# A graph aggregation with two matmul precisions: group 0 gets the other groups' column split, a redrawn start, and GpSimd additions paced by VectorE

## Chip, cores and metric

The kernel runs on one core of one Trainium2 chip. The metric is the device time of one execution in microseconds (us). The profiled execution took 795.22 us, of which 793.4 us are the span from its first to its last instruction.

## What is computed

```
h   = relu(layernorm(x))                 # x: 8192 x 128, float32, eps 1e-5
deg = adj.sum(axis=0)                    # adj: 8192 x 8192, float32
out = x + (adj.T @ h) * (1/deg)[:, None] # 1/deg is taken as 0 where it is infinite
```

`adj` is 256 MiB and is read once, so each piece of it passes through every engine once.

## The kernel before, in words

`adj` is cut into 4 groups `g` of 2048 columns, and each group into 64 tiles of 128 rows. One tile of one group is a unit: 1 MiB, one DMA, one of the `RAW = 6` slots of `adj_raw`. A group is written as `HEAD = 4` units (`i = None`) and then `ITERS = 10` iterations `i` of six units `k`, mostly in a hardware loop. Unit (i, k) of group 0 is tile 4 + 6i + k, so iteration 2 begins with unit 16, iteration 8 with unit 52, and group 1 with unit 64.

A unit's 16 blocks of 128 columns are of two kinds. The first `SPLIT[g]` blocks are split: ScalarE rounds them to fp32r (`adj_hi`, L354), VectorE subtracts to get the rest (`adj_lo`, L534), and TensorE makes three products of 512-column pieces (L729) with `h_fixed`, the rounded `h` and its rest (ScalarE, L359). The other `WHOLE[g]` blocks are multiplied in float32 as weights, with `h` and a column of ones as moving data (L705); the ones give their degree. The degrees of the split blocks are summed by GpSimd for the first `POOL_BLOCKS[g]` blocks, SBUF to SBUF (`deg_pool`, L278), and by VectorE for the rest, with the running sum in PSUM (L552).

`adj_hi`, `adj_lo` and `h_fixed` are rings of `RING = 3`, so ScalarE and VectorE can be at most three units ahead of TensorE (`wait_back(..., multiplied, ..., RING)`). SyncE issues a unit's DMA when TensorE, VectorE and GpSimd are all done with the unit six back.

`h` is made during group 0, in chunks of 6 tiles. In iteration `i`, ScalarE sums the rows of chunk i+2 (`sum_rows`, L323), VectorE turns them into `neg_mean` (`negative_mean(i + 2)`, L513), ScalarE sums squares (L331), VectorE makes `var_eps` one iteration later (`variance(i + 1)`, L518), GpSimd makes `rstd` by a power and `shift = neg_mean * rstd` (`chunk_scale(i + 1)`, L285 and L288), ScalarE normalises (L340) and rounds (L346), and VectorE makes the rest of `h` (`chunk_h_lo(i + 1)`, L524). There is a single buffer each for `neg_mean`, `var_eps`, `rstd` and `shift`, so `negative_mean(i + 2)` waits until `chunk_scale(i + 1)` has read the mean before it:

```
def negative_mean(i):
    wait_scale(dve, sums_ready, i - 2)
    wait_scale(dve, shift_ready, i - 1)
```

Each engine's order is the order of its program; no planner is at work. Before the change, GpSimd's additions of group 0 wait for the DMA of their unit alone; those of groups 1 to 3 also wait for VectorE's degree addition of the unit before. After each group VectorE finishes its output during the next group's first 22 units (`finish_during`).

Of the kernel before, what the change touches and what calls it, by code (L numbers as in the profile page):

```python
# [29 lines left out]
def build_gnn_kernel(nc: bass.Bass, x: bass.AP, adj: bass.AP, out: bass.AP):  # L30
# [6 lines left out]
    SPLIT = (10, 12, 12, 12)  # L37
# [7 lines left out]
    POOL_BLOCKS = (2, 4, 4, 4)  # L45
# [31 lines left out]
    with ExitStack() as ctx:  # L77
# [58 lines left out]
        head_var_ready = sem("head_var_ready")  # L136
        stats_ready = sem("stats_ready")
# [47 lines left out]

        def whole_bank_sums(g):
            return sums[:, WHOLE_BANK0:WHOLE_BANK0 + WHOLE_BANKS, 0:PER_BANK[g] * SUM_W]
# [14 lines left out]
        def _(sp):  # L202
# [21 lines left out]
            reload(0, None, 1, 3)  # L224
            load_x(2)
            reload(0, None, 3, HEAD)
            reload(0, 0, 0, RAW // 2)
            load_x(3)
            reload(0, 0, RAW // 2, RAW)
            reload(0, 1, 0, RAW)  # L230
            for n, (i0, i1) in enumerate(x_stretches):
                load_x(4 + n)
                with sp.Fori(i0, i1) as i:
                    reload(0, i, 0, RAW)
# [28 lines left out]
        def _(pool):  # L263
            def add_degrees(g, i, k):
                part = deg_pool[:, g % 2, 0:pool_cols(g)]
                adj_cols = adj_raw[:, slot(g, i, k, RAW), 0:pool_cols(g)]
                pool.wait_ge(adj_landed[slot(g, i, k, RAW)], 16 * uses(g, i, k))
                if g > 0:

                    wait_back(pool, deg_added, g, i, k, 1)  # L270
                if i is None and k == 0:
                    if g >= 2:

                        pool.wait_ge(degrees_turned, ROUNDS * (g - 1))
# [22 lines left out]
            pool.wait_ge(head_var_ready, 1)  # L297
            nc.gpsimd.tensor_tensor(rstd[:, 0:HEAD], var_eps[:, 0:HEAD], minus_half[:, 0:HEAD],
                                    ALU.pow).then_inc(head_step, 1)
            for k in range(HEAD):  # L300
                add_degrees(0, None, k)
                if k == 2:
                    chunk_scale(0)
# [15 lines left out]
        def _(act):  # L319
# [17 lines left out]
            def normalise(i):  # L337
                t0, n = chunk_tiles(i)
                for k in range(n):
                    last = nc.scalar.activation(h_all[:, t0 + k, 0:D], x_sb[:, t0 + k, :], ACT.Relu,  # L340
                                                bias=shift[:, k:k + 1], scale=rstd[:, k:k + 1])
                last.then_inc(relu_ready, 1)
# [86 lines left out]


            round_adj(0, None, 0)
            act.wait_ge(relu_ready, 1)
            round_h(None)
            wait_chunk(act, h_ready, None)
            fix_h(0, None, 0)
            for k in range(1, HEAD):
                round_and_fix(0, None, k)
            act.wait_ge(shift_ready, 1)
            normalise(0)
            act.wait_ge(relu_ready, 2)  # L440
            round_h(0)
            act.wait_ge(x_landed[2], 16)
            first_iteration(0, True, True)
            for n, (i0, i1) in enumerate(stretches):
                act.wait_ge(x_landed[3 + n], 16)
                with act.Fori(i0, i1) as i:
                    first_iteration(i, True, True)
# [18 lines left out]
        def _(dve):  # L466
            def head_relu():
                dve.wait_ge(x_landed[0], 16)
                for k in range(HEAD):
                    nc.vector.bn_stats(stats[:, k, :], x_sb[:, k, :]).then_inc(head_step, 1)  # L470
                for k in range(HEAD):
                    dve.wait_ge(head_step, k + 1)
                    nc.vector.bn_aggr(moments[:, k, :], stats[:, k, :]).then_inc(head_step, 1)
                dve.wait_ge(head_step, 2 * HEAD)
                nc.vector.tensor_scalar(var_eps[:, 0:HEAD], moments[:, 0:HEAD, 1], EPS, None,
                                        ALU.add).then_inc(head_var_ready, 1)
                for k in range(HEAD):
                    nc.vector.tensor_scalar(h_all[:, k, 0:D], x_sb[:, k, :], moments[:, k, 0:1],
                                            None, ALU.subtract).then_inc(head_step, 1)

                dve.wait_ge(head_step, 3 * HEAD + 1)
                for k in range(HEAD):
                    last = nc.vector.tensor_scalar(h_all[:, k, 0:D], h_all[:, k, 0:D],
                                                   rstd[:, k:k + 1], 0.0, ALU.mult, ALU.max)
                last.then_inc(relu_ready, 1)
# [35 lines left out]
            def chunk_h_lo(i):  # L521
# [4 lines left out]
                                        h_rounded[:, 0:n, :].bitcast(F32), ALU.subtract).then_inc(h_ready, 1)  # L526

# [109 lines left out]
            head_relu()  # L637
            chunk_h_lo(None)
# [7 lines left out]
            chunk_moments()  # L646
            add_degrees(0, None, 1)
            head_scale(0)
            split_adj(0, None, 2)
            add_degrees(0, None, 2)  # L650
            dve.wait_ge(x_landed[2], 16)
            chunk_stats(1)
            split_adj(0, None, 3)
            dve.wait_ge(stats_ready, 2)
            chunk_moments()
            add_degrees(0, None, 3)
            chunk_h_lo(0)
            head_scale(1)
            first_iteration(0, True, True)
            with dve.Fori(1, ITERS - 2) as i:  # L660
                first_iteration(i, True, True)
# [29 lines left out]
        def _(pe):  # L691
            WARM_UP = 22
# [111 lines left out]
            for g in range(GROUPS):  # L804
# [3 lines left out]
                i0 = 0  # L808
                if g > 0:
                    i0 = 3  # L810
                    for i in range(i0):
                        for k in range(RAW):
                            multiply(g, i, k, between=finish_between(g - 1, HEAD + RAW * i + k))
# [37 lines left out]
```

## Time and profile before

| what | value |
|---|---|
| median of 3 runs (lowest to highest) | 795.32 us (795.28 to 795.84) |
| profiled execution | 795.22 us |
| its span | 793.4 us |
| TensorE matmul busy | 784.8 us, 99% |
| VectorE busy | 771.7 us, 97% |
| ScalarE busy | 524.8 us, 66% |
| GpSimd busy | 575.0 us, 72% |
| DMA | 277.23 MB, mean 349 GB/s |

PE is TensorE's matmul, PEld its weight load, DVE VectorE, ACT ScalarE, POOL GpSimd, SP SyncE. Busy times are unions of instruction records. Where two instructions of one engine follow each other closely their records overlap by some 0.08 us, so the cost of an instruction in a row of others is the distance from its start to the next one's start. A record that is longer than its fellows of the same shape waited inside for something that is not a semaphore.

### The profile page before, as it was taken

The page shows a single profiled execution, that of the slowest core. Times are in us where ns is not written, and L with a number is a line of the kernel's source. Part 1 is how long each engine was busy: PE and PEld are TensorE (multiplying, and loading weights), DVE is VectorE, ACT ScalarE, POOL GpSimd, SP SyncE. Part 2 cuts the span into 40 slices and gives each one's busy share as a digit, 9 for nine tenths or more (in the row PEclk, how much of TensorE's full clock was granted, in tenths as well). Part 3 has the DMA queues.
Part 4 walks back from the last instruction along what each step waited for, and adds up shares of the span by engine and source line. Part 5 has one row for each costly group of instructions (what it writes and reads, how often), then busy time and mean ns, then how long its engine had stood idle before and what let it go on. Part 6 is the DMA issues. An engine that isn't in the chain of part 4 may idle for free.

```text
span 793.4 us, 14954 instructions
## 1 busy us (share of the span) xinstructions
PE 784.8 (99%) x4744; PEld 693.0 (87%) x4744; DVE 771.7 (97%) x684; ACT 524.8 (66%) x859; POOL 575.0 (72%) x284
## 2 busy tenths in 40 slices
PE   8899999999999999999999999999999999999997
PEld 8899999999988888888888888888888888888886
DVE  7899999999999999999999999999999999999997
ACT  4898888886765655665576556556667665665562
POOL 4443544443276889999959669999996768999993
PEclk9999999999999999999999999999999999999999
DMA  9999999999999999999999999999999999999991
GB/s 344 404 402 379 373 360 341 345 340 339 344 331 353 339 376 365 363 365 359 356 344 339 342 329 407 358 348 365 349 377 337 341 344 349 397 366 361 352 340 53
DMA packets 51806, 277.23 MB, mean 349 GB/s; under 512 B 4352, under 2 KB 18432, under 8 KB 19008
## 3 DMA queue, kind: packets, MB, share of 16 engines
q1 hardware_dynamic: 51776, 276.84, 95.5%
q8 instruction: 17, 0.28, 0.1%
q14 instruction: 13, 0.11, 0.0%
HBM read 272.63 MB, written 4.19 MB: 349 GB/s over the span
## 4 chain that ended last, share of the span: by engine, by line
PE 89%; DVE 3%; DMA 3%; issue 2%; ACT 1%; SPq 0%; ACTq 0%; DVEq 0%
PE sums L729 59%; PE sums L705 29%; DMA adj_raw<-in_adj_dram 3%; DVE sums L552 2%; DVE adj_lo L534 1%; DVE x_sb L576 1%; PE sums L760 1%; ACT adj_hi L354 0%; PE sums L775 0%; ACT h_all L331 0%; ACT h_all L340 0%; SPq L205 0%; ACT h_fixed L359 0%; SPq L219 0%; ACT h_all L323 0%
## 5 line engine op out<-in xcount | busy, mean ns | idle before, releaser
L278 POOL TENSOR_TENSOR deg_pool<-deg_pool,adj_raw 128x512 f32<-128x512 f32 (+1 forms) x252 | 542.0, 2151 | 148.5 <-DMA adj_raw<-in_adj_dram 60.1
L354 ACT ACTIVATE adj_hi<-adj_raw 128x1536 fp32r<-128x1536 f32 (+1 forms) x256 | 366.8, 1433 | 251.1 <-PE sums L729 232.5
L534 DVE TENSOR_TENSOR adj_lo<-adj_raw,adj_hi 128x1536 fp32r<-128x1536 f32 (+1 forms) x256 | 444.1, 1735 | 10.4 <-ACT adj_hi L354 8.1
L729 PE MATMUL sums<-adj_hi,h_fixed 128*128 128x512 f32 (+1 forms) x1536 | 411.4, 401 | 0.7 <-ACT h_fixed L359 0.6
L705 PEld LDWEIGHTS sums<-h_all,adj_raw 128*128 128x128 f32 x2304 | 292.0, 191 | 20.6 <-issue 1.7
L729 PEld LDWEIGHTS sums<-adj_hi,h_fixed 128*128 128x128 f32 x1536 | 265.5, 189 | 43.5 <-ACT h_fixed L359 1.1
L552 DVE TENSOR_TENSOR sums<-adj_raw,sums 128x1024 f32<-128x1024 f32 x248 | 301.9, 1217 | 0.0
L705 PE MATMUL sums<-h_all,adj_raw 128*128 (+1 forms) x2304 | 298.4, 275 | 1.9 <-ACT adj_hi L354 1.9
L729 PE MATMUL sums<-adj_lo,h_fixed 128*128 128x512 f32 (+1 forms) x768 | 211.6, 382 | 0.1
L729 PEld LDWEIGHTS sums<-adj_lo,h_fixed 128*128 128x128 f32 x768 | 139.9, 188 | 29.2 <-DVE adj_lo L534 0.6
L359 ACT ACTIVATE h_fixed<-h_all 128x256 fp32r (+1 forms) x256 | 101.9, 402 | 0.8 <-DVE h_all L524 0.8
L285 POOL TENSOR_TENSOR rstd<-var_eps,minus_half 128x6 f32<-128x6 f32 x10 | 15.8, 1583 | 44.3 <-DVE var_eps L518 41.6
L340 ACT ACTIVATE h_all<-x_sb,shift,rstd (+1 forms) x60 | 24.1, 480 | 0.0
L331 ACT ACTIVATE h_all<-x_sb,neg_mean (+1 forms) x48 | 18.5, 387 | 0.0
L323 ACT ACTIVATE h_all<-x_sb (+1 forms) x48 | 14.1, 295 | 0.0
L576 DVE SCALAR_TENSOR_TENSOR x_sb<-sums,inv_used,x_sb 128x128 f32<-128x128 f32 x50 | 13.8, 339 | 0.0
L524 DVE TENSOR_TENSOR h_all<-h_all,h_rounded 128x768 f32 (+2 forms) x11 | 10.8, 977 | 1.8 <-ACT h_rounded L346 1.8
L275 POOL COPY deg_pool<-adj_raw 128x512 f32<-128x512 f32 (+1 forms) x4 | 5.6, 1397 | 8.6 <-DVE deg_dve L549 7.8
L384 ACT ACTIVATE split_sums<-sums 128x512 f32<-128x512 f32 (+1 forms) x12 | 6.3, 580 | 7.9 <-PE sums L729 7.9
L775 PE MATMUL sums<-identity,split_sums 128*128 128x128 f32 x46 | 11.1, 274 | 0.3 <-ACT split_sums L384 0.3
L396 ACT ACTIVATE deg_seen<-sums 128x128 f32<-128x128 f32 x34 | 8.9, 277 | 3.3 <-PE sums L760 3.3
L288 POOL TENSOR_TENSOR shift<-neg_mean,rstd 128x6 f32<-128x6 f32 x10 | 10.2, 1024 | 0.8
(43 smaller groups left out, 120.1 us busy)
## 6 DMA issues: line engine op xcount, KB each, us to landing
adj_raw<-in_adj_dram SPq DMA_DIRECT2D x256, 1024.0 KB, 5.9
out_dram<-x_sb SPq DMA_DIRECT2D x3, 1024.0 KB, 8.6
x_sb<-in_x_dram SPq DMA_DIRECT2D x3, 768.0 KB, 12.1
out_dram<-x_sb SPq DMA_DIRECT2D x6, 128.0 KB, 2.1
x_sb<-in_x_dram SPq DMA_DIRECT2D x1, 384.0 KB, 6.1
x_sb<-in_x_dram SPq DMA_DIRECT2D x1, 256.0 KB, 2.8
out_dram<-x_sb SPq DMA_DIRECT2D x1, 256.0 KB, 2.4
x_sb<-in_x_dram SPq DMA_DIRECT2D x1, 0.5 KB, 9.4
```

What stands on the lines that cost most here:

```text
L278: nc.gpsimd.tensor_tensor(part, part, adj_cols, ALU.add).then_inc(pool_added, 1)
L285: nc.gpsimd.tensor_tensor(rstd[:, :], var_eps[:, :], minus_half[:, :], ALU.pow).then_inc(rstd_ready, 1)
L323: last = nc.scalar.activation(h_all[:, t0 + k, 0:D], x_sb[:, t0 + k, :], ACT.Copy, accum_out=row_sum[:, k:k + 1])
L331: last = nc.scalar.activation(h_all[:, t0 + k, 0:D], x_sb[:, t0 + k, :], ACT.Square, bias=neg_mean[:, k:k + 1], accum_out=square_sum[:, k: ...
L340: last = nc.scalar.activation(h_all[:, t0 + k, 0:D], x_sb[:, t0 + k, :], ACT.Relu, bias=shift[:, k:k + 1], scale=rstd[:, k:k + 1])
L354: nc.scalar.activation(adj_hi[:, s, 0:split_cols(g)], adj_raw[:, slot(g, i, k, RAW), 0:split_cols(g)], ACT.Copy).then_inc(hi_ready, 1)
L359: nc.scalar.activation(h_fixed[:, slot(g, i, k, RING), :, :], h_parts[:, tile_of(i, k), :, 0:D], ACT.Copy).then_inc(fixed_ready, 1)
L534: nc.vector.tensor_tensor(adj_lo[:, s, 0:cols], adj_raw[:, raw, 0:cols], adj_hi[:, s, 0:cols].bitcast(F32), ALU.subtract).then_inc(lo_read ...
L552: nc.vector.tensor_tensor(part, adj_cols, part, ALU.add).then_inc(deg_added, 1)
L576: return nc.vector.scalar_tensor_tensor(out=x_sb[:, rows, :], in0=total, scalar=inv_used[:, b:b + 1], in1=x_sb[:, rows, :], op0=ALU.mult, ...
L705: mm = nc.tensor.matmul(sums[:, WHOLE_BANK0 + j // PER_BANK[g], w:w + SUM_W], adj_raw[:, raw, c:c + P], h_all[:, t, 0:SUM_W], start=first ...
L729: mm = nc.tensor.matmul(sums[:, SPLIT_BANK0 + b, 0:w], weights, moving[:, s, c:c + w], start=first and p == 0, stop=last and p == 2, skip_ ...
```

## The change

Group 0 gets 12 split blocks of which GpSimd sums 4, as the others have. Its first 16 units (the head and iterations 0 and 1) are written out in a new order, with the head's four tiles of `h` made in two halves and new `x` transfers. GpSimd's additions wait for VectorE's subtraction of the same unit in those 16, and for VectorE's addition of the unit before after them; the last of each iteration also waits for `chunk_h_lo(i + 1)`. In the loop VectorE's `variance` and `negative_mean` are placed ahead of the subtraction of their unit instead of behind it.

```diff
-    SPLIT = (10, 12, 12, 12)
+    SPLIT = (12, 12, 12, 12)
-    POOL_BLOCKS = (2, 4, 4, 4)
+    POOL_BLOCKS = (4, 4, 4, 4)
-    x_parts = [0, HEAD, HEAD + RAW, HEAD + 3 * RAW, HEAD + 5 * RAW, HEAD + 7 * RAW, TILES]
-    stretches = [(1, 3), (3, 5), (5, ITERS - 2)]
+    HALF = HEAD // 2
+    x_parts = [0, HEAD] + [HEAD + RAW * n for n in (1, 2, 3, 5, 7, ITERS)]
+    stretches = [(2, 3), (3, 5), (5, ITERS - 2)]
...
 # GpSimd
             def add_degrees(g, i, k):
-                pool.wait_ge(adj_landed[slot(g, i, k, RAW)], 16 * uses(g, i, k))
-                if g > 0:
+                if g == 0 and (i is None or isinstance(i, int)):
+                    pool.wait_ge(lo_ready, unit(g, i, k) + 1)
+                else:
+                    pool.wait_ge(adj_landed[slot(g, i, k, RAW)], 16 * uses(g, i, k))
                     wait_back(pool, deg_added, g, i, k, 1)
+                    if g == 0 and k == RAW - 1:
+                        wait_chunk(pool, h_ready, i + 1)
...
-            with pool.Fori(0, ITERS - 1) as i:
+            for k in range(RAW):
+                add_degrees(0, 0, k)
+            for k in range(RAW):
+                add_degrees(0, 1, k)
+                if k == 0:
+                    chunk_scale(2)
+            with pool.Fori(2, ITERS - 1) as i:
                 for k in range(RAW):
                     add_degrees(0, i, k)
                     if k == 0:
                         chunk_scale(i + 1)
...
 # VectorE
+            def second_half_lo():
+                dve.wait_ge(rounded_ready, 1)
+                nc.vector.tensor_tensor(h_all[:, HALF:HEAD, SUM_W:SUM_W + D], h_all[:, HALF:HEAD, 0:D],
+                                        h_rounded[:, 0:HALF, :].bitcast(F32),
+                                        ALU.subtract).then_inc(h_ready, 1)
             def first_iteration(i, next_h=False, later_h=False):
                 for k in range(RAW):
-                    split_adj(0, i, k)
-                    if next_h and k == 0 and not (isinstance(i, int) and i == 0):
+                    if next_h and k == 0:
                         variance(i + 1)
                     if later_h and k == 1:
                         negative_mean(i + 2)
+                    split_adj(0, i, k)
                     add_degrees(0, i, k)
                     if next_h and k == 4:
                         chunk_h_lo(i + 1)
...
             split_adj(0, None, 0)
-            add_degrees(0, None, 0)
             dve.wait_ge(x_landed[1], 16)
             chunk_stats(0)
-            split_adj(0, None, 1)
             dve.wait_ge(stats_ready, 1)
             chunk_moments()
+            head_scale(0)
+            split_adj(0, None, 1)
+            add_degrees(0, None, 0)
+            second_half_lo()
...
+            add_degrees(0, 0, 4)
+            variance(2)
+            split_adj(0, 1, 0)
+            add_degrees(0, 0, 5)
+            negative_mean(3)
+            split_adj(0, 1, 1)
+            add_degrees(0, 1, 0)
+            add_degrees(0, 1, 1)
+            for k in range(2, RAW):
+                split_adj(0, 1, k)
+                add_degrees(0, 1, k)
+                if k == 4:
+                    chunk_h_lo(2)
-            with dve.Fori(1, ITERS - 2) as i:
+            with dve.Fori(2, ITERS - 2) as i:
                 first_iteration(i, True, True)
...
 # TensorE
-            WARM_UP = 22
+            WARM_UP = 14
...
             def multiply(g, i, k, first=False, last=False, between=nothing):
-                if g == 0 and k == 0:
+                if g == 0 and i is None:
+                    if k == 0:
+                        pe.wait_ge(head_relu_ready, 1)
+                    if k == HALF:
+                        wait_chunk(pe, relu_ready, None)
+                elif g == 0 and k == 0:
                     wait_chunk(pe, relu_ready, i)
-                pe.wait_ge(hi_ready, unit(g, i, k) + 1)
-                multiply_whole(g, i, k, first, last)
-                pe.wait_ge(fixed_ready, unit(g, i, k) + 1)
+                if g == 0 and (i is None or isinstance(i, int) and i < 2):
+                    pe.wait_ge(adj_landed[slot(g, i, k, RAW)], 16 * uses(g, i, k))
+                    multiply_whole(g, i, k, first, last)
+                    pe.wait_ge(hi_ready, unit(g, i, k) + 1)
+                else:
+                    pe.wait_ge(hi_ready, unit(g, i, k) + 1)
+                    multiply_whole(g, i, k, first, last)
+                wait_fixed(pe, g, i, k)
```

ScalarE's part of the 16 units (`iteration_0`, `iteration_1`) does the same instructions as before in another order, with `normalise` in halves.

## Rows read from the trace of the kernel before

**Rows 1.** The page's busy times, and SyncE's first wait in the view of waits.

```profile
PE 784.8 (99%) x4744; PEld 693.0 (87%) x4744; DVE 771.7 (97%) x684; ACT 524.8 (66%) x859; POOL 575.0 (72%) x284
SPq L205 <- PE sums L729: 124.0, 57, 7.0
```

**Rows 2.** Timeline of TensorE (start, us): unit 15 of group 0 and the next.

```profile
59.49 1.50 PE L705 MATMUL sums<-h_all,adj_raw 128*128 x12
...
62.57 0.50 PE L705 MATMUL sums<-h_all,adj_raw 128*128 x3
```

**Rows 3.** The same view of a unit of group 1, and the next's start.

```profile
316.89 1.05 PE L705 MATMUL sums<-h_all,adj_raw 128*128 x8
...
319.15 0.84 PE L729 MATMUL sums<-adj_lo,h_fixed 128*128 128x512 f32 x3
319.84 0.38 PE L705 MATMUL sums<-h_all,adj_raw 128*128 x2
```

**Rows 4.** Timeline of VectorE in group 1: one unit and the next's start.

```profile
304.06 1.74 DVE L534 TENSOR_TENSOR adj_lo<-adj_raw,adj_hi 128x1536 fp32r<-128x1536 f32 x1
305.73 1.22 DVE L552 TENSOR_TENSOR sums<-adj_raw,sums 128x1024 f32<-128x1024 f32 x1
306.87 1.74 DVE L534 TENSOR_TENSOR adj_lo<-adj_raw,adj_hi 128x1536 fp32r<-128x1536 f32 x1
```

**Rows 5.** Timelines at the end of group 0: VectorE's last subtraction, TensorE's last products.

```profile
203.12 1.49 DVE L534 TENSOR_TENSOR adj_lo<-adj_raw,adj_hi 128x1280 fp32r<-128x1280 f32 x1
...
209.52 0.40 PE L729 MATMUL sums<-adj_lo,h_fixed 128*128 128x512 f32 x1
...
210.81 0.38 PE L705 MATMUL sums<-h_all,adj_raw 128*128 128x129 f32 x2
```

**Rows 6.** Timelines in group 1's 23rd unit: VectorE's subtraction, TensorE's use of it.

```profile
277.98 2.63 DVE L534 TENSOR_TENSOR adj_lo<-adj_raw,adj_hi 128x1536 fp32r<-128x1536 f32 x1
280.67 0.96 PE L729 MATMUL sums<-adj_lo,h_fixed 128*128 128x512 f32 x3
```

**Rows 7.** All of L513 (min/median/max ns); timeline of VectorE over iteration 2's small steps.

```profile
L513 DVE TENSOR_SCALAR neg_mean<-row_sum x8: 611/686/692, 28.3 to 155.6; 128x6 f32<-128x6 f32 x8
...
62.62 0.16 DVE L518 TENSOR_SCALAR var_eps<-square_sum 128x6 f32<-128x6 f32 x1
62.69 1.22 DVE L552 TENSOR_TENSOR sums<-adj_raw,sums 128x1024 f32<-128x1024 f32 x1
...
65.39 0.69 DVE L513 TENSOR_SCALAR neg_mean<-row_sum 128x6 f32<-128x6 f32 x1
...
75.36 0.94 DVE L524 TENSOR_TENSOR h_all<-h_all,h_rounded 128x768 f32 x1
```

**Rows 8.** Timeline of GpSimd: the scale steps, early and in iteration 2.

```profile
18.64 0.20 POOL L288 TENSOR_TENSOR shift<-neg_mean,rstd 128x6 f32<-128x6 f32 x1
...
62.86 1.33 POOL L285 TENSOR_TENSOR rstd<-var_eps,minus_half 128x6 f32<-128x6 f32 x1 [4.91 <-DVE var_eps L518]
64.27 1.09 POOL L288 TENSOR_TENSOR shift<-neg_mean,rstd 128x6 f32<-128x6 f32 x1
65.32 0.73 POOL L278 TENSOR_TENSOR deg_pool<-deg_pool,adj_raw 128x256 f32<-128x256 f32 x1
```

**Rows 9.** Timelines of group 1: VectorE's subtractions and GpSimd's 512-column additions.

```profile
222.41 1.75 DVE L534 TENSOR_TENSOR adj_lo<-adj_raw,adj_hi 128x1536 fp32r<-128x1536 f32 x1
222.58 2.74 POOL L278 TENSOR_TENSOR deg_pool<-deg_pool,adj_raw 128x512 f32<-128x512 f32 x1 [4.81 <-DVE sums L552]
...
252.49 1.29 POOL L278 TENSOR_TENSOR deg_pool<-deg_pool,adj_raw 128x512 f32<-128x512 f32 x1
253.27 2.12 DVE L534 TENSOR_TENSOR adj_lo<-adj_raw,adj_hi 128x1536 fp32r<-128x1536 f32 x1
```

**Rows 10.** ScalarE's first rounding; busy time of the engines over the first 16 units.

```profile
6.68 1.27 ACT L354 ACTIVATE adj_hi<-adj_raw 128x1280 fp32r<-128x1280 f32 x1 [4.66 <-DMA adj_raw<-in_adj_dram]
...
9.11:61.22 52.11, 49.49 (x334) 44.60 (x334) 49.71 (x68) 43.91 (x110) 23.10 (x22) 1.00 1.04 401
```

The last row is of VectorE's first subtraction to its seventeenth: length, then busy us of PE, PEld, DVE, ACT and POOL, granted clock, DMA share and GB/s.

More of the change, by code:

```diff
@@ L184, in wait_scale, with wait_fixed @@
             eng.wait_ge(semaphore, i + 1)
+        def wait_fixed(eng, g, i, k):
+            if g == 0 and i is None and k < HALF:
+                eng.wait_ge(head_lo_ready, 1)
+            else:
+                eng.wait_ge(fixed_ready, unit(g, i, k) + 1 - HALF)
         def whole_bank_sums(g):
@@ L428, in first_iteration, with iteration_0 @@
                         sum_squares(i + 2, 3 * k - 12, 3 * k - 9)
+            def iteration_0():
+                for k in range(RAW):
+                    round_adj(0, 0, k)
+                    if k == 0:
+                        wait_chunk(act, h_ready, 0)
+                    fix_h(0, 0, k)
+                    if k == 1:
+                        act.wait_ge(x_landed[3], 16)
+                        sum_rows(2, 0, RAW // 2)
+                    if k == 2:
+                        wait_scale(act, shift_ready, 1)
+                        normalise(1, 0, RAW // 2)
+                    if k == 3:
+                        normalise(1, RAW // 2, RAW)
+                    if k == 4:
+                        wait_chunk(act, relu_ready, 1)
+                        round_h(1)
+                        sum_rows(2, RAW // 2, RAW)
+                    if k == 5:
+                        wait_scale(act, mean_ready, 0)
+                        sum_squares(2, 0, RAW)
@@ new lines, in iteration_1 @@
+            def iteration_1():
+                for k in range(RAW):
+                    round_adj(0, 1, k)
+                    if k == 0:
+                        wait_chunk(act, h_ready, 1)
+                    fix_h(0, 1, k)
+                    if k == 0:
+                        act.wait_ge(x_landed[4], 16)
+                    if k < 2:
+                        sum_rows(3, 3 * k, 3 * k + 3)
+                    if k == 3:
+                        wait_scale(act, shift_ready, 2)
+                        normalise(2, 0, RAW // 2)
+                    if k == 4:
+                        normalise(2, RAW // 2, RAW)
+                        wait_chunk(act, relu_ready, 2)
+                        round_h(2)
+                        wait_scale(act, mean_ready, 1)
+                    if k >= 4:
+                        sum_squares(3, 3 * k - 12, 3 * k - 9)
@@ L436, in _ @@
-            for k in range(1, HEAD):
-                round_and_fix(0, None, k)
+            round_and_fix(0, None, 2)
             act.wait_ge(shift_ready, 1)
-            normalise(0)
+            normalise(0, 0, RAW // 2)
+            round_and_fix(0, None, 3)
+            normalise(0, RAW // 2, RAW)
             act.wait_ge(relu_ready, 2)
             round_h(0)
-            act.wait_ge(x_landed[2], 16)
-            first_iteration(0, True, True)
+            iteration_0()
+            iteration_1()
@@ L444, in _ @@
             for n, (i0, i1) in enumerate(stretches):
-                act.wait_ge(x_landed[3 + n], 16)
+                if n > 0:
+                    act.wait_ge(x_landed[4 + n], 16)
                 with act.Fori(i0, i1) as i:
@@ L483, in head_relu, with head_subtract @@
+            def head_subtract(n):
+                for k in half(n):
+                    last = nc.vector.tensor_scalar(h_all[:, k, 0:D], x_sb[:, k, :], moments[:, k, 0:1],
+                                                   None, ALU.subtract)
+                last.then_inc(head_subtracted, 1)
+            def head_relu(n, ready):
+                dve.wait_ge(head_subtracted, n + 1)
+                dve.wait_ge(head_rstd_ready, n + 1)
+                for k in half(n):
                     last = nc.vector.tensor_scalar(h_all[:, k, 0:D], h_all[:, k, 0:D],
@@ L656, in _ @@
             add_degrees(0, None, 3)
-            chunk_h_lo(0)
-            head_scale(1)
-            first_iteration(0, True, True)
-            with dve.Fori(1, ITERS - 2) as i:
+            split_adj(0, 0, 2)
+            add_degrees(0, 0, 0)
+            split_adj(0, 0, 3)
+            add_degrees(0, 0, 1)
+            split_adj(0, 0, 4)
+            add_degrees(0, 0, 2)
+            negative_mean(2)
+            split_adj(0, 0, 5)
+            chunk_h_lo(1)
+            add_degrees(0, 0, 3)
@@ L807, in _ @@
                              between=finish_between(g - 1, k) if g > 0 else nothing)
[L808 to L813, printed above, removed]
+                i0 = 2 if g == 0 else 3
+                for i in range(i0):
+                    for k in range(RAW):
+                        multiply(g, i, k, between=(finish_between(g - 1, HEAD + RAW * i + k) if g > 0
+                                                   else nothing))
                 with pe.Fori(i0, ITERS - 1) as i:
```

106 lines of the change are left out of this document (69 added, 37 removed).

## The prediction

> **What bounds the kernel now.** I read the page first. TensorE and VectorE are both nearly full, and SyncE's DMA waits are for TensorE to free a slot: the transfers follow the engines [rows 1]. So the question is what a unit costs each engine, and who is last.
>
> The timeline of TensorE gives the unit. In group 0 it goes from 59.49 to 62.57, and from unit 16 to the end of the group TensorE is never idle: 62.57 to 210.81 is 148.24 us for 48 units, 3.09 each [rows 2, 5]. In group 1 a unit is 319.84 - 316.89 = 2.95 us [rows 3]. VectorE's unit there is 306.87 - 304.06 = 2.81: a subtraction step of 1.67 and an addition step of 1.13 or 1.14 [rows 4].
>
> Next I compared when VectorE finishes `adj_lo` with when TensorE takes it. At the last unit of group 0 it is done at 204.61 and used at 209.52: a lead of 4.9 us [rows 5]. At the 23rd unit of group 1, after VectorE has finished group 0's output, it is done at 280.61 and used at 280.67 [rows 6]. The reader should keep this: the lead with which VectorE enters group 1 is spent to the last tenth, so whatever is missing at its entry is paid there.
>
> **The change, part by part.** *Twelve split blocks.* TensorE's unit falls from 3.09 to 2.95 us, 9 us over 64 units, if TensorE stays last. VectorE's subtraction grows from 1.49 to 1.74 [rows 4, 5], 0.26 a unit by its 256 columns more. An iteration that makes `h` then costs VectorE 6 x 2.80 = 16.8, plus 0.07 for `var_eps`, 0.08 for `neg_mean` when nothing holds it (both steps are like the 0.07 from 62.62 to 62.69), and 0.87 for the rest of `h` (0.94 less the overlap) [rows 7]: 17.8 us. TensorE needs 6 x 2.95 = 17.7, and 18.5 before. So the gain is all but gone before any wait is counted, and VectorE is last.
>
> *The order of the small steps, and GpSimd tied.* This is the term that decides. Before, GpSimd had done its addition of unit (i, 0) long before and sat waiting 4.91 us for `var_eps`; from then to the end of `shift` took until 65.36, and `neg_mean` started at 65.39, hardly late [rows 7, 8]. After, GpSimd's addition of (i, 0) may not start before VectorE's addition of (i-1, 5) ends, which is just when VectorE issues `var_eps`. So that addition stands ahead of the power, and `neg_mean` is wanted one subtraction earlier.
>
> Two facts on the ports. GpSimd's addition of 512 columns takes 1.29 us when it starts with no subtraction under way, and then the subtraction that starts 0.78 us behind it takes 2.12 in place of 1.74; when the subtraction started first, GpSimd's took 2.74 and ended at 225.32, 1.16 after the subtraction's end at 224.16 [rows 9]. The two exclude each other, and the first one wins. `neg_mean`, six elements wide, took 0.69 and ended at 66.08, with GpSimd's addition, begun at 65.32, ending at 66.05 [rows 7, 8]: it is held too, and in all eight iterations alike, 0.61 to 0.69 [rows 7].
>
> The clock of one loop iteration, from VectorE's issue of `var_eps` at 0: subtraction 0.07 to 1.81; GpSimd's addition then runs to 1.81 + 1.16 = 2.97; 0.14 to the next instruction (the gap seen between GpSimd's neighbours is about that); the power and step 1.41 (62.86 to 64.27) makes 4.52; `shift` 0.20, as where nothing held it [rows 8], makes 4.72. VectorE has wanted `neg_mean` since 0.07 + 1.67 + 1.13 = 2.87. As before, GpSimd's next addition starts with the end of `shift`, ahead of `neg_mean`, and holds it 1.29 us, now of 512 columns: 6.01. The subtraction of (i, 1) starts at 5.95. Then 5 x 2.80 and 0.87: the iteration takes 20.8 us, 3.0 more than the work in it, against 18.5 before. Iterations 2 to 7 have this wait: 6 x 20.8 = 124.9. If GpSimd's addition gets the ports first at the start, the subtraction is late by what GpSimd is early; the power then stands behind the subtraction, and I get 5.8 in place of 5.95.
>
> The Trainium skill has the port rule: in "SBUF — State Buffer", section "SBUF: two separate sides", the pair shared by VectorE and GpSimd is an exclusive lock that the first starter keeps for its whole instruction. By it too `neg_mean` waits the full addition, so the sum stays at 20.8; but it also says that if `neg_mean` were ahead by a hair it would lose nothing, which is the second case below. "GPSIMD Engine Reference", section "Instruction dispatch", puts a two-input body at some 2.5 cycles an element; for 512 elements at the 1.2 GHz of its specifications my estimate is 1.07 us, and the iteration would be 0.3 shorter. The row says 1.29, and I keep the row.
>
> *Iterations 8 and 9.* `neg_mean` is gone, so there is no wait. From VectorE's issue of `var_eps` of iteration 8 the first unit ends at 1.81 + 0.69 (319.15 to 319.84 [rows 3]) = 2.5, and 11 more take 32.4; 0.1 for the rest of `h`: 35.0.
>
> *The first 16 units.* Before, VectorE worked 49.71 us from its first subtraction to its seventeenth, in 52.11 [rows 10]. After, the first can start when ScalarE's first rounding is done: 6.68 + 1.5 = 8.2. Work: 49.7 + 16 x 0.26 + 0.4 for the split tile of `h` = 54.3. New: GpSimd's addition waits for the subtraction of its own unit, starts 0.1 behind its end and ends at 1.39, while VectorE's next subtraction is wanted at 1.05 and so comes some 0.2 late; over the places where a subtraction follows at once that is 2, of which the collisions already in the 49.7 cover about 1. And `neg_mean(3)` waits after `split_adj(0, 1, 0)`: 0.1 + 1.29 + 0.14 + 1.41 + 0.20 = 3.1 after its end, wanted at 1.05: 2.1. So iteration 2 begins on VectorE at 8.2 + 54.3 + 1 + 2.1 = 65.6; I say 65.3. This is the softest term: between 62 (collisions and wait hidden) and 68 (each scale step pushes an addition onto a subtraction, 1.29 each). TensorE's earlier start and the 8 fewer warm-up products gain nothing then, as VectorE is last from about unit 1 on; if that cover were gone they would be worth some 2 us.
>
> *ScalarE.* In the first 16 units it was busy 43.91 us of 52.11 [rows 10]. Even if its 256 more columns cost what VectorE's do, 16 x 0.26, that is 48.1 in the 57 that VectorE will take; it stays hidden, but with an iteration of 17.8 it would not be far off.
>
> *The sum.* TensorE begins group 1 at 65.3 + 124.9 + 35.0 = 225.2, before at 210.81: +14.4. VectorE enters group 1 with a lead of 7 x 0.14 = 1.0 in place of 4.9, of which all was used: +3.9. The four more transposes that TensorE does in group 1 lie under that, and the output of group 0 is 16 blocks as before. After that everything is as before. 795.22 + 18.3 = 813.5 us; the profiled execution is within 0.1 of the median.
>
> **The rivals.** *A, the above:* 813.5, own range 808 to 819.
> *B, `neg_mean` is not held.* If VectorE's `neg_mean` gets in before GpSimd's next addition, that addition falls beside VectorE's own work and each of six iterations is 1.3 shorter: 813.5 - 7.8 = 805.7. Against it: GpSimd won eight times of eight.
> *C, no wait.* If the scale steps are done when VectorE asks, an iteration is 17.8: 18.1 us less over six, 795.4 with the head at 65.3, no change; with the head at 62, 792, faster. It would need `shift` at 2.9, and GpSimd's addition, power and `shift` alone take 1.16 + 1.41 + 0.20 = 2.8 without any wait for the subtraction. It decides from a wait under 0.1 us an iteration with the head as I have it, or under 0.5 with the head at 62. For it: the twelve-block split does work at 2.95 a unit in group 1. If TensorE stayed last all through, up to 9 us and 2 of the start could be had: 784.
> *D, the head is worse.* Each scale step shifts GpSimd onto a subtraction, and `var_eps` is held by the tail of an addition in every iteration (0.1 to 0.3): 820 or more.
>
> **How the numbers follow.** A 0.66, B 0.12, C 0.16 (of it 0.05 no change and 0.11 faster), D 0.06. The measurement tells 0.2%, 1.6 us, from no change. Slower has A, B and D, 0.84. The predicted time is A's. The range reaches down over B to 797, where slower ends, and up to 821: it leaves out C and part of D, under 0.2.
>
> **What would show it.** Right: VectorE's `neg_mean` starts some 4.7 us after `var_eps` in iterations 2 to 7, with a wait of about 1.8 put down to `shift`, and its record is about 1.3 long; var_eps to var_eps is 20.8; TensorE idles in group 0 for `adj_lo`, not for ScalarE or a DMA; its unit is 2.95 in iterations 8 and 9; the 23rd unit of group 1 comes some 18 later than before. Wrong: iterations near 17.8, a `neg_mean` record of 0.2 (B), iteration 2 beginning far from 65 on VectorE, or ScalarE last in the loop. What would break it is that GpSimd does not wait for the subtraction as in group 1, or that its addition before the power is started earlier than I read the tie to allow.

## The result, and the profile after

| | before | after |
|---|---|---|
| median | 795.52 us (795.28 to 795.84, 4 runs) | 816.14 us (815.19 to 817.6, 4 runs) |
| profiled execution, span | 795.22, 793.4 us | 815.19, 813.3 us |

The ratio is 1.0261, 95% interval 1.0247 to 1.0275: slower by 20.6 us. The forecast was 813.5, so the sum is 2.6 short of the median. The page's busy times, against [rows 1], show VectorE as full as before over a longer span, and TensorE less full:

```profile
span 813.3 us, 14421 instructions
...
PE 787.7 (97%) x4476; PEld 678.5 (83%) x4476; DVE 787.1 (97%) x687; ACT 539.3 (66%) x862; POOL 648.9 (80%) x285
```

The waits of 66 to 190 us, iterations 2 to 7 (us in total, times, longest), say what is late. TensorE waits for `adj_lo` alone, once an iteration, and VectorE for `shift`, once an iteration. ScalarE waits for `shift` too, up to 2.8 us, which does not delay VectorE in these six:

```profile
PEld sums L868 <- DVE adj_lo L637: 14.1, 10, 2.8
ACT adj_hi L385 <- POOL shift L308: 12.0, 6, 2.8
PE sums L868 <- DVE adj_lo L637: 10.1, 6, 2.4
DVE neg_mean L610 <- POOL shift L308: 9.7, 6, 1.6
```

VectorE's timeline in iteration 4 answers to [rows 7]:

```profile
107.49 0.16 DVE L615 TENSOR_SCALAR var_eps<-square_sum 128x6 f32<-128x6 f32 x1
107.56 1.74 DVE L637 TENSOR_TENSOR adj_lo<-adj_raw,adj_hi 128x1536 fp32r<-128x1536 f32 x1
109.23 1.22 DVE L655 TENSOR_TENSOR sums<-adj_raw,sums 128x1024 f32<-128x1024 f32 x1
112.07 1.24 DVE L610 TENSOR_SCALAR neg_mean<-row_sum 128x6 f32<-128x6 f32 x1 [1.62 <-POOL shift L308]
113.22 1.75 DVE L637 TENSOR_TENSOR adj_lo<-adj_raw,adj_hi 128x1536 fp32r<-128x1536 f32 x1
```

and GpSimd's, in the same iteration, to [rows 8]:

```profile
107.73 2.73 POOL L298 TENSOR_TENSOR deg_pool<-deg_pool,adj_raw 128x512 f32<-128x512 f32 x1
110.42 1.34 POOL L305 TENSOR_TENSOR rstd<-var_eps,minus_half 128x6 f32<-128x6 f32 x1
111.83 0.20 POOL L308 TENSOR_TENSOR shift<-neg_mean,rstd 128x6 f32<-128x6 f32 x1
111.99 1.29 POOL L298 TENSOR_TENSOR deg_pool<-deg_pool,adj_raw 128x512 f32<-128x512 f32 x1
```

Read them together. The addition of (4, 0) starts at 107.73, behind the subtraction that started at 107.56, and ends at 110.46. The power follows it; `shift` ends at 112.03. `neg_mean` starts at 112.07, 1.62 us late, but the next addition began at 111.99 and holds it until 113.3. The subtraction of (4, 1) starts at 113.22, 5.73 after `var_eps`, where the forecast had 5.95. Most of the difference is the gap of 0.14 that the forecast had put between the addition and the power: the power starts at 110.42, as the addition ends.

The landmarks that give the terms of the sum, from timelines of VectorE (`var_eps` of iterations 2 and 8) and of TensorE (first product of group 1; `adj_lo` of its 23rd unit, as in [rows 6]):

```profile
66.12 0.35 DVE L615 TENSOR_SCALAR var_eps<-square_sum 128x6 f32<-128x6 f32 x1
...
189.88 0.16 DVE L615 TENSOR_SCALAR var_eps<-square_sum 128x6 f32<-128x6 f32 x1
```

```profile
228.99 0.38 PE L844 MATMUL sums<-h_all,adj_raw 128*128 128x129 f32 x2
...
300.78 0.73 PE L868 MATMUL sums<-adj_lo,h_fixed 128*128 128x512 f32 x2 [0.52 <-DVE adj_lo L637]
```

| term | forecast | measured |
|---|---|---|
| VectorE begins iteration 2 | 65.3 | 66.1 |
| iterations 2 to 7 | 124.9 (6 x 20.8) | 123.8 (6 x 20.6) |
| iterations 8 and 9, to TensorE's start of group 1 | 35.0 | 39.1 |
| that start, against 210.81 before | +14.4 | +18.2 |
| added by the 23rd unit of group 1 (280.67 before) | +3.9 | +1.9 |
| sum, on the span | +18.3 | +20.1; at the end +19.9 |

Two terms are off, by 4.1 and by 2.0, in opposite directions. The first is iteration 8. VectorE's timeline there:

```profile
192.76 1.75 DVE L637 TENSOR_TENSOR adj_lo<-adj_raw,adj_hi 128x1536 fp32r<-128x1536 f32 x1
...
198.91 2.73 DVE L637 TENSOR_TENSOR adj_lo<-adj_raw,adj_hi 128x1536 fp32r<-128x1536 f32 x1 [0.47 <-ACT adj_hi L385]
```

GpSimd's:

```profile
192.82 2.88 POOL L305 TENSOR_TENSOR rstd<-var_eps,minus_half 128x6 f32<-128x6 f32 x1
195.77 1.59 POOL L308 TENSOR_TENSOR shift<-neg_mean,rstd 128x6 f32<-128x6 f32 x1
197.32 6.89 POOL L298 TENSOR_TENSOR deg_pool<-deg_pool,adj_raw 128x512 f32<-128x512 f32 x4
```

and ScalarE's:

```profile
197.39 1.49 ACT L385 ACTIVATE adj_hi<-adj_raw 128x1536 fp32r<-128x1536 f32 x1 [5.64 <-POOL shift L308]
```

In this iteration VectorE has no `neg_mean` to wait for, so its subtraction of (8, 1) starts 0.06 us before the power and keeps the ports that the two engines share; `shift` then stands behind the next one and ends at 197.36, 7.5 us after `var_eps` in place of 4.5. ScalarE waits 5.64 us for it before rounding unit (8, 3), VectorE for ScalarE. After that ScalarE's and GpSimd's lateness costs VectorE two subtractions of 2.7. The iteration takes 20.6 us although the wait that the forecast priced is not in it.

### The profile page after: what moved, and what is told of

Read it like the earlier page. It is cut to its first block, busy times and chain, and to the rows that moved or that the text cites. A ratio compares the mean times of both kernels' runs of the same rounds, so it can differ in the third digit from the quotient of the medians.

```text
span 813.3 us, 14421 instructions
## 1 busy us (share of the span) xinstructions
PE 787.7 (97%) x4476; PEld 678.5 (83%) x4476; DVE 787.1 (97%) x687; ACT 539.3 (66%) x862; POOL 648.9 (80%) x285
## 4 chain that ended last, share of the span: by engine, by line
PE 67%; DVE 12%; issue 11%; POOL 8%; ACT 1%; DMA 1%; DVEq 0%; POOLq 0%; SPq 0%; ACTq 0%
PE sums L868 46%; PE sums L844 20%; POOL deg_pool L298 6%; DVE sums L655 5%; DVE adj_lo L637 4%; POOL rstd L305 1%; DVE x_sb L679 1%; DMA adj_raw<-in_adj_dram 1%; PE sums L910 1%; ACT adj_hi L385 1%; PE sums L925 0%; POOL shift L308 0%; DVE sums L647 0%; DVE inv_finite L672 0%; ACT h_all L370 0%
## 5 line engine op out<-in xcount | busy, mean ns | idle before, releaser
L298 POOL TENSOR_TENSOR deg_pool<-deg_pool,adj_raw 128x512 f32<-128x512 f32 x252 | 619.3, 2458 | 139.4 <-DVE sums L655 71.7
L385 ACT ACTIVATE adj_hi<-adj_raw 128x1536 fp32r<-128x1536 f32 x256 | 380.6, 1487 | 251.5 <-PE sums L868 215.8
L637 DVE TENSOR_TENSOR adj_lo<-adj_raw,adj_hi 128x1536 fp32r<-128x1536 f32 x256 | 455.9, 1781 | 6.4 <-ACT adj_hi L385 4.3
L868 PE MATMUL sums<-adj_hi,h_fixed 128*128 128x512 f32 x1536 | 428.8, 412 | 2.7 <-ACT h_fixed L390 2.6
L844 PEld LDWEIGHTS sums<-h_all,adj_raw 128*128 128x128 f32 x2048 | 270.4, 193 | 22.3 <-issue 1.8
L844 PE MATMUL sums<-h_all,adj_raw 128*128 (+1 forms) x2048 | 273.0, 277 | 0.8 <-ACT adj_hi L385 0.8
L868 PE MATMUL sums<-adj_lo,h_fixed 128*128 128x512 f32 x768 | 221.5, 395 | 16.5 <-DVE adj_lo L637 16.2
L370 ACT ACTIVATE h_all<-x_sb,shift,rstd 128x128 f32<-128x128 f32 (+1 forms) x60 | 24.4, 480 | 0.6 <-POOL shift L308 0.6
L305 POOL TENSOR_TENSOR rstd<-var_eps,minus_half 128x6 f32<-128x6 f32 x10 | 16.4, 1637 | 4.7 <-DVE var_eps L603 4.7
L610 DVE TENSOR_SCALAR neg_mean<-row_sum 128x6 f32<-128x6 f32 x8 | 7.8, 970 | 11.6 <-POOL shift L308 11.6
L361 ACT ACTIVATE h_all<-x_sb,neg_mean (+1 forms) x48 | 18.5, 388 | 0.6 <-DVE neg_mean L610 0.6
L621 DVE TENSOR_TENSOR h_all<-h_all,h_rounded 128x768 f32 (+1 forms) x10 | 10.9, 1089 | 0.0
```

Source lines behind the costliest of these rows:

```text
L305: nc.gpsimd.tensor_tensor(rstd[:, :], var_eps[:, :], minus_half[:, :], ALU.pow).then_inc(rstd_ready, 1)
L385: nc.scalar.activation(adj_hi[:, s, 0:split_cols(g)], adj_raw[:, slot(g, i, k, RAW), 0:split_cols(g)], ACT.Copy).then_inc(hi_ready, 1)
L637: nc.vector.tensor_tensor(adj_lo[:, s, 0:cols], adj_raw[:, raw, 0:cols], adj_hi[:, s, 0:cols].bitcast(F32), ALU.subtract).then_inc(lo_read ...
L844: mm = nc.tensor.matmul(sums[:, WHOLE_BANK0 + j // PER_BANK[g], w:w + SUM_W], adj_raw[:, raw, c:c + P], h_all[:, t, 0:SUM_W], start=first ...
L868: mm = nc.tensor.matmul(sums[:, SPLIT_BANK0 + b, 0:w], weights, moving[:, s, c:c + w], start=first and p == 0, stop=last and p == 2, skip_ ...
```

## The experiments

Each is told against the kernel before (795.4 us in all three groups of runs; the first row, the changed kernel, is that of the result, against 795.5). "Iteration" is the distance between VectorE's subtractions of (i, 0) and (i+1, 0) in iterations 3 to 7, where it is steady to 0.02 us.

| kernel | time, us | ratio, 95% interval | iteration, us | iteration 8 |
|---|---|---|---|---|
| changed kernel | 816.1 | 1.0247 to 1.0275 | 20.6 | 20.6 |
| scale steps first | 807.3 | 1.0127 to 1.0161 | 19.4 | 18.9 |
| untied | 813.8 | 1.0213 to 1.0247 | 20.4 | 18.9 |
| small steps in their old places | 811.1 | 1.0179 to 1.0213 | 20.2 | 19.0 |
| own means | 801.6 | 1.0056 to 1.0092 | 18.0 | 20.6 |
| own means, mean behind | 815.0 | 1.0228 to 1.0259 | 20.8 | 20.6 |
| own means, iterations 8 and 9 mended | 798.7 | 1.0025 to 1.0056 | 18.0 | 18.9 |
| before, split only | 811.8 | 1.0189 to 1.0224 | 20.3 | 19.0 |
| before, tie only | 795.6 | 0.9993 to 1.0012 | 18.5 (TensorE) | 18.5 (TensorE) |
| changed, ten blocks | 793.0 | 0.9959 to 0.9981 | 18.5 (TensorE) | 18.5 (TensorE) |
| own means, mended, ten blocks | 792.6 | 0.9954 to 0.9978 | 18.5 (TensorE) | 18.5 (TensorE) |

**Scale steps first.**

```diff
             with pool.Fori(2, ITERS - 1) as i:
                 for k in range(RAW):
-                    add_degrees(0, i, k)
                     if k == 0:
                         chunk_scale(i + 1)
+                    add_degrees(0, i, k)
```

> The changed kernel with GpSimd's scale steps (the power and shift) placed ahead of its addition of unit (i, 0) in the loop. Theory (GpSimd's addition in front of the scale steps makes VectorE's neg_mean late): the power runs behind the subtraction of (i, 0) alone and ends at about 3.0 us after var_eps, shift at 3.3, the addition of (i, 0) then holds neg_mean for 1.29, so the subtraction of (i, 1) starts 1.2 earlier than in the changed kernel (4.5 in place of 5.7) and an iteration takes 19.4 in place of 20.6; in iteration 8 shift comes some 2.5 us earlier and ScalarE hardly waits for it, which gives back up to 4 more. Together 816.1 - 7 - 4 = 805. Rival (the 256 more columns on VectorE are the cost, the place of GpSimd's steps is not): 816, iteration 20.6.

Measured 807.3, iteration 19.4. The cause holds, with one detail otherwise: `neg_mean`, at 147.54, was not held (0.17 us); the addition came a moment later, at 147.55, and held the subtraction behind it, which cost the same. VectorE's timeline:

```profile
147.54 0.17 DVE L610 TENSOR_SCALAR neg_mean<-row_sum 128x6 f32<-128x6 f32 x1 [0.36 <-POOL shift L308]
147.72 2.76 DVE L637 TENSOR_TENSOR adj_lo<-adj_raw,adj_hi 128x1536 fp32r<-128x1536 f32 x1
```

**Own means.** `neg_mean` gets a column for every tile, and the wait goes with its reason. The lines that read it, not shown, take the new columns.

```diff
-        neg_mean = sb("neg_mean", [P, RAW])
+        neg_mean = sb("neg_mean", [P, TILES])
...
             def negative_mean(i):
                 wait_scale(dve, sums_ready, i - 2)
-                wait_scale(dve, shift_ready, i - 1)
-                nc.vector.tensor_scalar(neg_mean[:, :], row_sum[:, :], -1.0 / D, None,
+                nc.vector.tensor_scalar(neg_mean[:, bass.ds(HEAD + RAW * i, RAW)], row_sum[:, :], -1.0 / D, None,
```

> The changed kernel with a column of its own for the mean of every tile, so that negative_mean(i + 2) need not wait for shift. Rival (the wait of neg_mean for shift is the cost by itself): the 3 us a loop iteration come back, iteration 17.8, 816.1 - 6 x 2.8 = 799. Theory (the late thing is GpSimd's chain; VectorE's wait only lets it through): the power and shift now stand behind the subtractions of (i, 1) and (i, 2), shift ends some 7.4 us after var_eps as in iteration 8 of the changed kernel, ScalarE waits for it ahead of unit (i, 3) and VectorE for ScalarE; every iteration is like iteration 8, 20.7: 814 to 818, no gain.

Measured 801.6, iteration 18.0, close to the forecast's 17.8 of work. My theory of this run fell: I expected iteration 8's starvation in every iteration, and it was in iterations 2 and 8 alone (20.7 and 20.6). GpSimd's timeline and VectorE's in a middle iteration say why:

```profile
143.08 1.33 POOL L305 TENSOR_TENSOR rstd<-var_eps,minus_half 128x6 f32<-128x6 f32 x1
```

```profile
143.01 0.16 DVE L609 TENSOR_SCALAR neg_mean<-row_sum 128x6 f32 x1
143.15 1.76 DVE L636 TENSOR_TENSOR adj_lo<-adj_raw,adj_hi 128x1536 fp32r<-128x1536 f32 x1
```

The power is 0.07 us ahead of the subtraction, because `neg_mean` delays the latter. In iteration 8 it was 0.06 behind. The margin is thin: in iteration 2, with `neg_mean` in front as well, the two records start 0.01 apart, and the power is the one that is held. GpSimd's timeline and VectorE's there:

```profile
68.28 2.95 POOL L305 TENSOR_TENSOR rstd<-var_eps,minus_half 128x6 f32<-128x6 f32 x1
```

```profile
68.22 0.16 DVE L609 TENSOR_SCALAR neg_mean<-row_sum 128x6 f32 x1
68.29 1.75 DVE L636 TENSOR_TENSOR adj_lo<-adj_raw,adj_hi 128x1536 fp32r<-128x1536 f32 x1
```

The next run tests whether it is `neg_mean` that lets the power through.

**Own means, mean behind.**

```diff
                     if next_h and k == 0:
                         variance(i + 1)
-                    if later_h and k == 1:
-                        negative_mean(i + 2)
                     split_adj(0, i, k)
+                    if later_h and k == 1:
+                        negative_mean(i + 2)
```

> The kernel with a column for every mean (801.6), and neg_mean moved back behind the subtraction of (i, 1). The theory now: after GpSimd's addition of (i, 0), its power and VectorE's subtraction of (i, 1) start within 0.07 us of each other and the first takes the ports. In the kernel with own columns neg_mean's 0.08 us ahead of that subtraction lets the power through (143.08 against 143.15); in its iteration 8, without neg_mean, the power came second (179.12 against 179.06) and the iteration took 20.6 in place of 18.0. Taking neg_mean from in front should turn every iteration into the latter kind: 20.6, 814 to 818. Rival (iteration 8 is long for another reason, the missing neg_mean has no part in it): 801 to 803.

Measured 815.0, iteration 20.8: moving one instruction of 0.08 us costs 2.7 us in each of iterations 3 to 7; iterations 2 and 8 were long already. GpSimd's power and, from VectorE's timeline, the subtraction that is now ahead of it:

```profile
109.36 2.88 POOL L305 TENSOR_TENSOR rstd<-var_eps,minus_half 128x6 f32<-128x6 f32 x1
```

```profile
109.30 1.75 DVE L636 TENSOR_TENSOR adj_lo<-adj_raw,adj_hi 128x1536 fp32r<-128x1536 f32 x1
```

**Own means, iterations 8 and 9 mended.** The GpSimd part:

```diff
-            with pool.Fori(2, ITERS - 1) as i:
+            with pool.Fori(2, ITERS - 2) as i:
...
+            chunk_scale(ITERS - 1)
+            for k in range(RAW):
+                add_degrees(0, ITERS - 2, k)
...
-                if g == 0 and (i is None or isinstance(i, int)):
+                if g == 0 and (i is None or isinstance(i, int) and i < 2):
...
```

> The kernel with a column for every mean, and two more edits of GpSimd's program: iteration 8 written out with its scale steps ahead of its first addition, and the additions of iteration 9 tied to VectorE's addition of the unit before, as in the loop, in place of the subtraction of their own unit. Theory: in iteration 8 shift ends at 4.7 us in place of 7.5 after var_eps, ScalarE and VectorE do not wait for it, 2.5 to 3 back; in iteration 9 the unit goes from 2.98 to 2.81 on VectorE, 1 back: 801.6 - 4 = 797 to 798. Rival (these waits lie off the path): 801.6.

Measured 798.7; iteration 8 fell from 20.6 to 18.9 and iteration 9 from 17.7 to 16.8. Both waits were on the path; iteration 8 gave 1.7, less than I expected, since the additions then lag and one holds a subtraction for 1.1. Iteration 2 still takes 20.7 here, the power held as under own means; at 18.0 the kernel would be at some 796, an estimate from these two lengths.

**Before, split only.** In the kernel before, `SPLIT = (12, 12, 12, 12)` and `POOL_BLOCKS = (4, 4, 4, 4)`, nothing else.

> The kernel before with the split and GpSimd's four blocks alone: 12 and 4 in group 0, start and waits as before. Theory (VectorE is last with 12 blocks even before any wait: 17.8 us of work in an iteration, and free-running additions of 1.29 us each hold neg_mean by 1.2 and some subtractions): iteration 19.5 to 20.5, TensorE waits for adj_lo in group 0, 803 to 812. Rival (TensorE's shorter unit, 2.95 for 3.09, would have paid and the ties and the order lost it): 787 to 793.

Measured 811.8, at the top of what I gave. The longer split with GpSimd's longer addition, without ties, new order or new start, costs 16.4 of the 20.6 us. In VectorE's timeline two steps are held by free-running additions, by 1.1 us each:

```profile
111.69 1.25 DVE L513 TENSOR_SCALAR neg_mean<-row_sum 128x6 f32<-128x6 f32 x1
...
123.41 2.84 DVE L534 TENSOR_TENSOR adj_lo<-adj_raw,adj_hi 128x1536 fp32r<-128x1536 f32 x1
```

**Before, tie only.** With 10 and 2 blocks, `wait_back(pool, deg_added, g, i, k, 1)` in the loop of group 0 as well.

> The kernel before (10 blocks, 2 of them GpSimd's, VectorE's small steps in their old places) with one thing of the change: in the loop of group 0 GpSimd's additions wait for VectorE's addition of the unit before. Theory (the tie puts an addition ahead of the scale steps, but with 10 blocks VectorE has 15.2 + 1.6 us of work in an iteration of 18.5 and the addition is 0.73): the wait for shift costs VectorE about 0.3 to 1, an iteration stays TensorE's at 18.5, and the collisions of GpSimd with the other subtractions go: 795.5, no change. Rival (the tie is harmful whatever the split): 802 or more.

Measured 795.6, the same. `shift` came 3.28 us after `var_eps` began in place of 2.74, and TensorE did not notice.

**Changed, ten blocks; and the mended kernel with ten blocks.** In each, `SPLIT` and `POOL_BLOCKS` of group 0 back to 10 and 2.

> The changed kernel with 10 split blocks and 2 of GpSimd's in group 0, nothing else. Theory (order and ties are dear only because VectorE is last): from var_eps VectorE's 2.6 us of work, GpSimd's addition 0.6 behind the subtraction, the power, shift and a held neg_mean bring the subtraction of (i, 1) to 4.6, and the iteration is 18.1 on VectorE, below TensorE's 18.5: 793 to 797. Rival (the waits cost 3 us an iteration whatever the split): 810.

> The kernel of the run before with 10 split blocks and 2 of GpSimd's in group 0, as before the change. What it keeps of the change are the redrawn 16 units, the ties and the places of the small steps. Theory: VectorE has 16.3 us of work in an iteration of 18.5, TensorE is last from iteration 2 on with 3.09 a unit, and the redrawn start, which was spoilt by VectorE's longer work, begins TensorE 2 us earlier: unit 16 starts at 60 to 61 in place of 62.6, 793 to 794. Rival (the redrawn start gains nothing with any split): 795 to 796.

Measured 793.0 and 792.6, both faster than the kernel before by 0.3%; both intervals lie below 1. In the first, `shift` comes 3.7 us after `var_eps`, `neg_mean` is held 0.69, and VectorE's iterations of 17.9 stay under TensorE's 18.5. Where unit 16 starts on TensorE, against 62.57 in [rows 2], in the changed kernel with ten blocks:

```profile
61.49 0.72 PE L844 MATMUL sums<-h_all,adj_raw 128*128 x5
```

and in the mended one:

```profile
59.93 0.83 PE L846 MATMUL sums<-h_all,adj_raw 128*128 x6
```

So the redrawn start is worth 1.1 us, and 2.6 without its wait for `shift`; with twelve blocks unit 16 starts at 65.9. The last version is the fastest found; the two intervals overlap. The median of the first fell by 2.4, of which unit 16 shows 1.1; where the rest arises is not shown. `SPLIT` and `POOL_BLOCKS` were changed together in every run, so the shares of VectorE's longer subtraction and of GpSimd's longer addition are not told apart.

**Untied.** The two waits of the tie taken out of group 0's loop of the changed kernel.

> The changed kernel with the two ties of GpSimd's additions taken out of group 0's loop (they wait for the DMA alone, as before the change). Theory: the addition of (i, 0) is done before var_eps is issued, so the power starts at 0.25 us and, held by the subtraction of (i, 0), ends at 3.0, shift at 3.3; VectorE's wait shrinks to 0.4, but the additions that GpSimd then makes in a row start beside neg_mean and hold it or the next subtraction for 1.3: iteration 19.4 to 20.4, 806 to 813. Rival (the tie has no part, the wait for shift stays): 816, 20.6.

Measured 813.8, just above what I gave: iteration 20.4. VectorE's wait fell from 1.62 to 0.36 us, as expected, and the additions took it back: `neg_mean` held 1.25 and, after `chunk_h_lo`, a subtraction of 2.85. Being tied or not is worth 0.2 us an iteration as long as the rest stays.

**Small steps in their old places.** In the changed kernel's `first_iteration`, `split_adj` ahead of `variance` and `negative_mean` again.

> The changed kernel with VectorE's var_eps and neg_mean of the loop back behind the subtraction of their unit. Theory (the tied addition ahead of the scale steps is what is late, wherever VectorE asks): from the subtraction of (i, 0) GpSimd's addition ends at 2.9, the power loses the ports to the subtraction of (i, 1), which starts at 2.87, and ends at 5.8, shift at 6.1, neg_mean, wanted at 4.5, is held to 7.3: 2.7 us an iteration, 20.5, 813 to 817. Rival (the new places of the two steps made the wait): 18.0 to 19.0, 800 to 806.

Measured 811.1, iteration 20.2, below what I gave, and by another way than I wrote. VectorE's timeline:

```profile
106.84 1.75 DVE L637 TENSOR_TENSOR adj_lo<-adj_raw,adj_hi 128x1536 fp32r<-128x1536 f32 x1
108.51 1.26 DVE L615 TENSOR_SCALAR var_eps<-square_sum 128x6 f32<-128x6 f32 x1
109.69 1.22 DVE L655 TENSOR_TENSOR sums<-adj_raw,sums 128x1024 f32<-128x1024 f32 x1
110.82 1.75 DVE L637 TENSOR_TENSOR adj_lo<-adj_raw,adj_hi 128x1536 fp32r<-128x1536 f32 x1
112.66 1.25 DVE L610 TENSOR_SCALAR neg_mean<-row_sum 128x6 f32<-128x6 f32 x1
```

The addition of (i, 0) takes the ports at the end of the subtraction and holds `var_eps` itself, 1.1 us; then the power is early enough, `shift` comes in time, and `neg_mean` is held by the next addition. Two holds in place of one hold and one wait.

## Why the prediction was right, and where it missed

*What is last.* Right. VectorE becomes last in group 0, and ten blocks undo it (816.1 to 793.0). The 17.8 us of work without a wait was 18.0 when the wait was gone (own means, iterations 3 to 7).

*The wait.* Right for this kernel, in mechanism and size: 3.0 us an iteration forecast, 2.6 given back by own means in iterations 3 to 7 (20.6 to 18.0). Its three parts were each seen: the addition ahead of the power (scale steps first: 1.2), the wait, and the hold of `neg_mean` in all six iterations, 1.24 long. Rival B, that it is not held, did not occur in the changed kernel; where it did, in the run with the scale steps first, the subtraction behind was held instead, so B's 7.8 us would not have come back either. Rival C, no wait, had 792 to 795.4; its condition was not met, and even mended the kernel is at 798.7. Rival D's held `var_eps` was seen in iteration 2 alone (0.35; 0.16 after it).

*The order and the tie as "the term that decides".* Not borne out. The prediction laid the 3.0 us on these two. Without both the iteration is still 20.3 (split only), without the tie 20.4, with the small steps in their old places 20.2: the wait then shrinks or goes, and holds of about 1.1 us each take its place. What the runs show as the cost is twelve and four blocks, where these small steps, the subtractions and GpSimd's additions want the same ports; in these runs the tie and the places of the small steps choose which step pays.

*The first 16 units.* 66.1 for 65.3, inside its bounds. Its wait before `negative_mean(3)` was 1.91 us for the 2.1 forecast. ScalarE, which the forecast had as hidden, held VectorE up once, for 1.55 us ahead of the subtraction at 16.69.

*Iterations 8 and 9: this step failed.* "`neg_mean` is gone, so there is no wait." It measured 39.1 for 35.0. I had priced VectorE's own waits only. With no pause of VectorE, the power and `shift` each stood behind a subtraction, and ScalarE, whose wait for `shift` I had taken as covered, became late. On TensorE iteration 8 took 20.6 (189.70 to 210.35) and iteration 9 took 18.6 (to 228.99), for 17.7 each. The 0.9 of iteration 9 is a second oversight. Its index is a constant, so its additions wait for the subtraction of their own unit, and VectorE's unit is 2.98 there (213.35 to 216.33 between subtractions) and not 2.80. So VectorE has built no lead when the last unit comes, whose products are ordered by bank and ask for `adj_lo` at the third: TensorE waited 0.60 us for it, and the unit took 3.84.

*The lead into group 1: too large.* 3.9 forecast, 1.9 measured. The lead itself was as forecast, 1.05 at group 1's first unit (`adj_lo` done at 230.20, used at 231.25); its price was not. I took all of the 4.9 us of lead as work that VectorE still had to do. VectorE needed 72.4 us before from its first to its 23rd subtraction's end in group 1 (208.18 to 280.61), and 70.5 after (230.20 to 300.72). 1.1 of the difference is one subtraction: before, with a full lead, VectorE waited for ScalarE until 209.50, GpSimd's addition began at 209.45, and the subtraction took 2.86; after, VectorE came straight from its addition and the subtraction took 1.74. In the timelines of VectorE, before and after:

```profile
209.50 2.86 DVE L534 TENSOR_TENSOR adj_lo<-adj_raw,adj_hi 128x1536 fp32r<-128x1536 f32 x1 [0.19 <-ACT adj_hi L354]
```

```profile
231.25 1.74 DVE L637 TENSOR_TENSOR adj_lo<-adj_raw,adj_hi 128x1536 fp32r<-128x1536 f32 x1
...
298.61 2.11 DVE L637 TENSOR_TENSOR adj_lo<-adj_raw,adj_hi 128x1536 fp32r<-128x1536 f32 x1
```

0.3 is the wait ahead of that subtraction (from the copy before it 1.41 us, after 1.13), and 0.5 is the 23rd subtraction itself, 2.63 in [rows 6] and 2.11 after. Part of a full lead is lost to such waits and holds without cost, so it is not all work still to be done.

The two misses, +4.1 and -2.0, and -0.3 of the first two terms are the 1.8 by which the 23rd unit of group 1 comes later than forecast; the whole profiled execution is 1.7 longer. That the sum came out so near is in part luck: two misses of opposite sign, with nothing that ties them.

## What to carry to other kernels

When an instruction of GpSimd is tied to VectorE, write out the order in which the two will ask for the shared ports, and price a hold at what is left of the other's instruction (additions and subtractions here; the power held nothing); a small step that others wait for must not stand behind a long one on the same queue. Count an engine's work in the slowest kind of iteration before giving it more: here 0.26 us a unit on VectorE ate the 0.14 that TensorE got. A wait that looks harmful can be the gap through which another engine gets its turn, so after taking it out look for who is starved. An order that rests on 0.07 us is not to be built on: it held in five iterations and failed in the one before them.

## What the runs showed of the hardware

A start earlier by 0.07 us decides 2.7 us an iteration. Under own means the power started 0.06 to 0.08 ahead of the subtraction in iterations 3 to 7 and went through each time; with the mean behind, the subtraction started 0.05 to 0.07 ahead in iterations 2 to 8 and won each time. At 0.01 apart (iteration 2 of own means) the records did not tell which would win.

The power does not hold the ports as an addition does. Begun at 109.86 and lasting to 111.19 in the run with the small steps in their old places, it did not lengthen the subtraction begun at 110.82 (1.75 us). The same is in own means above, with the power at 143.08 and the subtraction at 143.15 (1.76), and in the kernel before, where the power ran from 62.86 to 64.19 [rows 8] and VectorE's timeline has:

```profile
63.82 1.48 DVE L534 TENSOR_TENSOR adj_lo<-adj_raw,adj_hi 128x1280 fp32r<-128x1280 f32 x1
```

Waiting, it does stand behind a subtraction (2.88 above). The Trainium skill ("SBUF — State Buffer", "SBUF: two separate sides") has the first starter keep the shared port pair for its whole instruction. For additions and subtractions the traces agree (2.73 for 1.29 and 2.76 for 1.75, above), for this power they do not.

TensorE's granted clock fell after some of its waits in the changed kernel. In iteration 2 (length, busy us of PE, PEld, DVE, ACT, POOL, granted clock, DMA share, GB/s):

```profile
69.00:74.60 5.60, 3.19 (x18) 2.48 (x17) 3.99 (x4) 3.72 (x8) 3.01 (x4) 1.00 0.81 326
74.60:79.20 4.60, 4.60 (x18) 3.97 (x17) 4.60 (x4) 4.06 (x10) 4.06 (x2) 0.63 0.64 232
79.20:82.20 3.00, 3.00 (x19) 2.63 (x18) 3.00 (x4) 2.74 (x7) 2.86 (x2) 1.00 0.58 167
```

In the first stretch TensorE waited 2.41 us for `adj_lo`; in the next the granted clock was 0.63 in the mean, so for most of it at 1.2 and not 2.4 GHz, and unit 18 took 4.57 us in place of 2.95. It happened in iterations 2, 4 and 6 (0.66 and 0.69 in the latter two) and cost nothing, since VectorE's iteration was 20.6 with it and without.
